# Layer-0 attention rows as 4 groups of 4 queries, upper queries first, k_stack loads split, and nine identity matmuls ahead of x

### What does this kernel compute?

```python
# per batch element; S = 256, D = 128, H = 16, dh = 8
xn = layernorm(x)
q, k, v = xn @ Wq.T + bq, ctx @ Wk.T + bk, ctx @ Wv.T + bv    # split into heads
Srel = skew(einsum('bhsd,ld->bhsl', q, Er))                   # entry [s, t] is q[s] . Er[t - s + S - 1]
attn = softmax(where(causal, (q @ k.T + Srel) / sqrt(dh), -inf))
x = x + attn @ v
x = x + moe_top2_of_16(layernorm(x))                          # layer-0 mixture of experts, gelu
x = x + decoder(layernorm(x), ctx)                            # self-attention, cross-attention, feed-forward
x = x + moe_top4_of_16_grouped(layernorm(x))                  # layer-1 mixture, silu, shared expert
```

### What was edited?

The 16 queries of a block are divided into 4 groups of 4, one for each group of 32 partitions. `wq_rep` and `rep_q` become a quarter as large; `rep` is 64 matmuls of 32 output rows and 64 columns in place of 16 of 128 and 256, and the relative term is 16 matmuls of 32 x 32 weights for each pair in place of 4 of 128 x 128. The pairs run with the upper half of the queries first (widths 160, 192, 224, 256), then the lower half (width 128 each, in place of 32, 64, 96, 128). The residual and norm are done for one tile of 128 queries at a time, the first of them between the last pairs. The turn of ctx has its own bank and is read by VectorE. The cross-attention keys and values are computed between pairs. Each load of `k_stack` is three loads, one for each of the three copies. Nine matmuls of the identity run before x arrives. The host tables (`cols`, `er`) follow the new order and are left out below.

```diff
+QUAD = 4
+SHIFTS = BLK // QUAD
+HALF = PAIRS // 2
+PAIR_ORDER = (*range(HALF, PAIRS), *range(HALF))
+RELW = SEQ - BLK + P
...
+WARM_START = 9
...
-    return ([("load", b, None), ("stat", b, "X"), ("wide", b, 0), ("wide", b, 1), ("norm", b, ("X", None)),
-             ("wide", b, 2), ("wide", b, 3), ("turn", b, None), ("q0", b, None)] + rep[0:4] + [("ctx", b, None)] + rep[4:6]
-            + [("k0", b, None)] + rep[6:8] + [("v", b, 0), ("v_aug", b, 0)] + rep[8:]
-            + [("pair", b, s) for s in range(PAIRS + 3)]
-            + [("x1", b, "attention"), ("stat", b, "X1"), ("k", b, 2), ("v", b, 2), ("norm", b, ("X1", None)),
-               ("split", b, "k"), ("v_aug", b, 2), ("turn", b, None), ("base", b, "X1"), ("route", b, 0)]
+    pairs = [("pair", b, i) for i in range(PAIRS + 3)]
+    return ([("load", b, None), ("stat", b, "X"), ("wide", b, None), ("norm", b, ("X", None)), ("turn", b, None), ("ctx", b, None),
+             ("q0", b, None)] + [("rep", b, h) for h in range(HEADS)] + [("k0", b, None), ("v", b, 0), ("v_aug", b, 0)]
+            + pairs[0:2] + [("k", b, 2), ("split", b, "k")] + pairs[2:4] + [("v", b, 2), ("v_aug", b, 2)] + pairs[4:PAIRS]
+            + [("x1", 1, "attention")] + pairs[PAIRS:PAIRS + 1] + [("stat", 1, "X1")]
+            + pairs[PAIRS + 1:PAIRS + 2] + [("norm", 1, ("X1", None)), ("turn", 1, None)] + pairs[PAIRS + 2:]
+            + [("x1", 0, "attention"), ("stat", 0, "X1"), ("norm", 0, ("X1", None)), ("turn", 0, None), ("base", b, "X1"),
+               ("route", b, 0)]
...
-        own_q = sb("own_q", [P, BLOCKS, HG, BLK])
+        own_q = sb("own_q", [P, BLOCKS, QUAD, HG, SHIFTS])
...
-        rep_q = hid[:, :, :, :].rearrange("p s c t -> p (s c t)").rearrange("p (a x) -> p a x", a=BLOCKS)
-        wq_rep = pT[:, 0:4, :].rearrange("p k t -> p (k t)").rearrange("p (h r d) -> p h r d", h=HEADS, r=BLK)
+        rep_q = hid[:, 0, :, :].rearrange("p c t -> p (c t)").rearrange("p (a h r) -> p a h r", a=BLOCKS, r=SHIFTS)
+        wq_rep = pT[:, 0, :].rearrange("p (h r d) -> p h r d", h=HEADS, r=SHIFTS)
...
-        REP_BANKS = (*R, H[0])
+        REP_BANKS, CTX_BANK = (R[0], R[1], H[0], M), R[2]
...
-            return 2 * BLK * (s + 1)
-        def pair_slot(s, hg, pos):
-            return 4 * (s % 2) + 2 * hg + pos
-        def pair_turns(s):
-            return [(s, 0, 0)] if s < PAIRS // 2 else [(2 * s - PAIRS // 2, 1, 0), (2 * s - PAIRS // 2 + 1, 2, 1)]
-        def pair_turns_before(s):
-            return s if s < PAIRS // 2 else 2 * s - PAIRS // 2
+            return P if s < HALF else 2 * BLK * (s + 1)
+        def pair_slot(i, hg, pos):
+            return 4 * (i % 2) + 2 * hg + pos
+        def pair_turns(i):
+            return [(2 * i, 1, 0), (2 * i + 1, 2, 1)] if i < HALF else [(i + HALF, 0, 0)]
+        def pair_turns_before(i):
+            return 2 * i if i < HALF else i + HALF
+        def pair_tile(q):
+            return 1 - q // 2
...
-                              ap=[[0, PARTS], [n, PARTS * DH], [1, n // 2]])
-                load(k_stack[:, a - 1, HEADS // 2 * half:HEADS // 2 * (half + 1), :], src, k_stacked[a - 1][half])
+                              ap=[[n, PARTS * DH], [1, n // 2]])
+                for copy in range(PARTS):
+                    rows_ = slice(PARTS * DH * copy, PARTS * DH * (copy + 1))
+                    load(k_stack[rows_, a - 1, HEADS // 2 * half:HEADS // 2 * (half + 1), :].rearrange("p h t -> p (h t)"), src,
+                         k_stacked[a - 1][half])
...
             g.memset(v_aug[:, :, :, :, :], 1.0).then_inc(const, 1)
+            g.wait_ge(ident_set, 1)
+            g.tensor_copy(idt_b[:, :], idt[:, :]).then_inc(causal_set, 1)
+            g.memset(causal[:, BLK:], CAUSAL).then_inc(causal_set, 1)
+            g.memset(p0_s[:, :, P:], 0.0).then_inc(p0_clear, 1)
             g.wait_ge(er_in, 16)
             g.tensor_scalar(er_s[:, :], er_s[:, :], SCALE, None, ALU.mult).then_inc(er_scaled, 1)
-            g.wait_ge(ident_set, 1)
-            g.tensor_copy(idt_b[:, :], idt[:, :]).then_inc(causal_set, 1)
             g.wait_ge(col_in, 16)
-            g.tensor_copy(causal[:, :], col[:, COL_CAUSAL:COL_CAUSAL + 2 * BLK]).then_inc(causal_set, 1)
-            g.memset(p0_s[:, :, :], 0.0).then_inc(p0_clear, 1)
+            g.tensor_copy(causal[:, 0:BLK], col[:, COL_CAUSAL:COL_CAUSAL + BLK]).then_inc(causal_set, 1)
...
                 for k in range(HG):
-                    t.done(act.activation(own_q[:, :, k, :], Y[:, 0:SEQ].rearrange("p (a r) -> p a r", r=BLK), ACT.Identity,
+                    t.done(act.activation(own_q[:, :, :, k, :], tokens, ACT.Identity,
                                           bias=col[:, COL_BQH + k:COL_BQH + k + 1], scale=col[:, COL_OWN + k:COL_OWN + k + 1]),
...
+            def turn_ctx():
+                pe.wait_ge(c_in, 16)
+                free(CTX_BANK)
+                for i in range(TILES):
+                    ins = pe.transpose(CTX_BANK[:, P * i:P * (i + 1)], C[:, i, :], idt[:, :])
+                ins.then_inc(ctx_turned, 1)
+                read_by(CTX_BANK, (ctx_read, 1))
...
-                bank_ = REP_BANKS[h // 2 % len(REP_BANKS)]
-                if h % 2 == 0:
+                bank_ = REP_BANKS[h // GROUP]
+                lo = BLOCKS * SHIFTS * (h % GROUP)
+                if h == 0:
+                    pe.wait_ge(wq_spread, 1)
+                if h % GROUP == 0:
                     free(bank_)
-                    pe.wait_ge(wq_spread, h // 4 + 1)
-                ins = pe.matmul(bank_[:, SEQ * (h % 2):SEQ * (h % 2 + 1)], wq_rep[:, h, :, :].rearrange("p r d -> p (r d)"),
-                                xT[:, :], start=True, stop=True)
-                if h % 2:
+                tokens = xT[:, :].rearrange("p (a g r) -> p a g r", g=QUAD, r=SHIFTS)
+                for g in range(QUAD):
+                    ins = pe.matmul(bank_[32 * g:32 * (g + 1), lo:lo + BLOCKS * SHIFTS],
+                                    wq_rep[:, h, :, :].rearrange("p r d -> p (r d)"), tokens[:, :, g, :], start=True, stop=True)
+                if h % GROUP == GROUP - 1:
                     ins.then_inc(rep_mm, 1)
                     read_by(bank_, (rep_ready, h + 1))
...
-                            pe.matmul(banks[hg][:, SEQ * pos:SEQ * pos + w], rep_q[:, a, P * hg:P * (hg + 1)], er_s[:, at:at + w],
-                                      start=pos == 0, stop=False)
+                            for g in range(QUAD):
+                                mine = slice(32 * g, 32 * (g + 1))
+                                pe.matmul(banks[hg][mine, SEQ * pos:SEQ * pos + w],
+                                          rep_q[mine, a, HG * hg:HG * (hg + 1), :].rearrange("p h r -> p (h r)"),
+                                          er_s[mine, at:at + w], start=pos == 0, stop=False)
                     for pos in range(2):
-                        hi = SEQ * pos + w
-                        lo = hi - BLK * (2 - pos)
+                        lo, hi = SEQ * pos + BLK * (2 * s + pos), SEQ * pos + w
                         for hg in range(2):
                             pe.matmul(banks[hg][:, lo:hi], idt_b[:, :], causal[:, 0:hi - lo], start=False, stop=False)
                     for pos in range(2):
                         for hg in range(2):
                             mine = slice(HG * DH * hg, HG * DH * (hg + 1))
                             ins = pe.matmul(banks[hg][:, SEQ * pos:SEQ * pos + w],
-                                            own_q[mine, 2 * s + pos, :, :].rearrange("p h r -> p (h r)"), k_nat[mine, 0:w],
+                                            own_q[mine, 2 * s + pos, :, :, :].rearrange("p g h r -> p (g h r)"), k_nat[mine, 0:w],
...
+                                weights = pT0[:, tile + tc, a0:a0 + 4, :].rearrange("p a (y g h r) -> p a y g h r", y=2, g=QUAD, h=HG)
+                                ins = pe.matmul(O[32 * c:32 * c + VCOL, P * group + lo:P * group + lo + 4 * BLK],
+                                                v_aug[:, 0, tc, head, :], weights[:, :, head // HG, :, head % HG, :],
+                                                start=tc == 0, stop=tc == tile)
...
-                        pe.wait_ge(k_stacked[a - 1][half], 16)
+                        pe.wait_ge(k_stacked[a - 1][half], 16 * PARTS)
...
             pe.wait_ge(ident_set, 1)
+            for _ in range(WARM_START):
+                pe.matmul(Y[:, 0:P], idt[:, :], idt[:, :], start=True, stop=True)
             pe.wait_ge(o_clear, 1)
...
-            def widen(k):
-                if k == 0:
-                    v.wait_ge(wq_in, 16)
-                heads = slice(GROUP * k, GROUP * (k + 1))
-                once = wa_s[:, W_Q[0], GROUP * DH * k:GROUP * DH * (k + 1)].rearrange("p (h d) -> p h d", d=DH)
-                t.done(v.tensor_copy(wq_rep[:, heads, :, :], once.unsqueeze(2).to_broadcast([P, GROUP, BLK, DH])), wq_spread)
+            def widen():
+                v.wait_ge(wq_in, 16)
```

(99 more changed lines are left out.)

76 lines of the change are left out of this document (36 added, 40 removed).

### Where does the old version spend its time?

One profiled execution on the slowest core, in us unless ns is written; L12 is line 12 of the kernel. 1 busy time (PEld: TensorE's weight loads), 2 busy tenths in 40 slices (PEclk: granted clock), 3 DMA queues, 4 the chain that ended last, 5 costly groups with the idle time before them and its releaser, 6 DMA issues.

```text
span 197.6 us, 3828 instructions; the slowest of 8 cores (194.8 to 197.6 us)
## 1 busy us (share of the span) xinstructions
PE 155.8 (79%) x1356; PEld 130.4 (66%) x1356; DVE 114.5 (58%) x407; ACT 96.2 (49%) x254; POOL 37.1 (19%) x51
## 2 busy tenths in 40 slices
PE   0798999997649999999395359988876976678765
PEld 0576998885538889999274257766754754667654
DVE  3278121643166155263489446995796876788573
ACT  3350333554233774520135528974896972338640
POOL 2799500000010000000990000000000000102342
PEclk9999658999785899999759958999999999589999
DMA  6999995000001110000002410000120000000000
GB/s 104 233 310 330 309 327 225 9 0 5 0 0 40 56 67 0 3 0 0 0 13 66 110 79 18 3 0 20 27 50 32 3 0 3 0 0 3 16 2 13
DMA packets 7071, 12.24 MB, mean 62 GB/s; under 512 B 2236, under 2 KB 4956, under 8 KB 6924
## 3 DMA queue, kind: packets, MB, share of 16 engines
q1 hardware_dynamic: 6764, 11.86, 20.5%
q10 hardware_dynamic: 288, 0.14, 0.2%
HBM read 11.07 MB, written 0.92 MB: 61 GB/s over the span
## 4 chain that ended last, share of the span: by engine, by line
PE 54%; DVE 18%; ACT 11%; DMA 10%; issue 6%; SPq 0%; POOL 0%; DVEq 0%; ACTq 0%
PE bank L1072 8%; PE bank L1084 7%; DMA q_half<-q_dram 6%; PE bank L895 6%; PE bank L905 4%; PE bank L919 4%; ACT soft L700 4%; PE bank L989 3%; PE bank L1112 3%; PE bank L977 2%; PE bank L1005 2%; ACT own_q L652 2%; DVE soft L1343 2%; PE bank L823 2%; DVE hid L1302 2%
## 5 line engine op out<-in xcount | busy, mean ns | idle before, releaser
L700 ACT ACTIVATE soft<-soft,nmax 128x256 f32<-128x256 f32 x64 | 28.2, 499 | 14.6 <-DVE nmax L1343 14.4
L1343 DVE CUSTOM_DVE_ANT_0 soft<-bank,mbias 128x256 f32<-128x256 f32 x64 | 24.0, 419 | 10.8 <-PE bank L977 10.7
L989 PE MATMUL bank<-idt,soft 128*128 128x128 f32 x128 | 21.0, 291 | 1.0 <-ACT soft L700 0.8
L668 ACT ACTIVATE soft<-bank,nmax 128x32 f32<-128x32 f32 (+7 forms) x32 | 9.5, 381 | 24.5 <-DVE nmax L1315 18.3
L989 PEld LDWEIGHTS bank<-idt,soft 128*128 128x128 f32 x128 | 15.8, 149 | 4.4 <-ACT soft L700 3.0
L1072 PE MATMUL bank<-xT,w_s 128*128 128x256 f32 x64 | 17.3, 428 | 0.0
L1315 DVE TENSOR_REDUCE nmax<-bank 128x2 f32<-128x64 f32 (+7 forms) x16 | 6.6, 453 | 18.4 <-PE bank L905 18.4
L823 PE MATMUL bank<-idt,ns 128*128 128x128 f32 x12 | 4.0, 383 | 15.1 <-DVE ns L1235 13.6
L422 POOL TENSOR_SCALAR w_s<-k_full,col 128x256 f32<-128x256 f32 x10 | 9.1, 930 | 34.9 <-PE bank L1084 34.9
L1072 PEld LDWEIGHTS bank<-xT,w_s 128*128 128x128 f32 x64 | 13.6, 220 | 2.2
L977 PE MATMUL bank<-k_stack,q_half 72*128 72x256 bf16 x44 | 8.9, 293 | 7.5 <-DMA q_half<-q_dram 6.7
(11 more groups left out here) (177 smaller groups left out, 333.7 us busy)
## 6 DMA issues: line engine op xcount, KB each, us to landing
w_s<-w_in SPq DMA_DIRECT2D x8, 512.0 KB, 12.1
wm_s<-wm_in SPq DMA_DIRECT2D x1, 1728.0 KB, 20.0
k_stack<-k_dram SPq DMA_DIRECT2D x4, 288.0 KB
row<-rows_in SPq DMA_DIRECT2D x1, 640.0 KB, 10.7
q_half<-q_dram SPq DMA_DIRECT2D x2, 288.0 KB
wf_s<-wf_in SPq DMA_DIRECT2D x1, 512.0 KB, 19.5
wa_s<-wa_in SPq DMA_DIRECT2D x1, 384.0 KB, 15.9
k_dram<-k_parts SPq DMA_DIRECT2D x6, 64.0 KB
```

What stands on the lines that cost most here:

```text
L668: t.done(act.activation(p0_s[:, k, 0:w], PAIR_BANKS[s % 2][hg][:, SEQ * pos:SEQ * pos + w], ACT.Exp, bias=nmax0[:, k:k + 1]), pair_exped)
L700: t.done(act.activation(p_s[:, m % 3, lo:hi], sc_s[:, m % 3, lo:hi], ACT.Exp, bias=nmax[:, m % HEADS, j:j + 1], scale=-1.0), exped)
L989: ins = pe.transpose(bank_[:, to:to + P], p_s[:, e % 3, lo:lo + P], idt[:, :])
L1343: t.done(v.tensor_tensor_reduce(sc_s[:, m % 3, lo:hi], score_bank(m)[:, lo:hi], add, -SCALE, BIG, ALU.add, ALU.min, nmax[:, m % HEADS, j:j ...
```

### How long did it take before?

| what | value |
|---|---|
| profiled execution: its own time, its span | 199.38 us, 197.6 us |
| spans of the 8 cores | 194.8 to 197.6 us |
| mean granted TensorE clock of the cores | 0.896 to 0.913 |
| busy share of the span: PE, DVE, ACT, POOL | 79%, 58%, 49%, 19% |
| chain that ended last: PE, DVE, ACT, DMA, issue | 54%, 18%, 11%, 10%, 6% |
| granted clock in 15-20, 20-25, 25-30, 30-35, 35-50 us | 1.00, 0.59, 0.50, 0.88, 1.00 |
| PE busy in the same five stretches | 4.03, 5.00, 5.00, 5.00, 13.70 us |
| granted clock and PE busy in 50-55 us | 0.66, 3.43 us |
| granted clock and PE busy in 55-60 us | 0.84, 2.20 us |
| granted clock and PE busy in 60-65 us | 0.50, 5.00 us |

### What was predicted before the run?

Up to the turned norm at 59 us it took a serial chain as the bound: spreading the queries, TensorE through eight pairs, a tail of engines taking turns. Sum: 199.4 - 7 (head) - 4 (tail) = 188.4 us, range 184 to 194.

### What happened to the run time?

New time over old: 0.940, so faster.

The changed kernel runs in 0.940 of the time before (95% interval 0.928 to 0.953), beside a median of 199.24 us before. The runs that the comparison uses took 186.36 and 188.74 us; two others (199.0 and 201.1 us), in which the clock of one die was held down, are left out of it. That is some 12 us less.

The account below looks back on a forecast made before the run.

Parts of the forecast that it names:

- The head: Start up to the first pair: a quarter of the columns to select, first pair near 12 us, 7 us gained.
- the own queries: Head: their chain (8.36 us plus 3.75) was to become the limit on the start of the first pair.
- The identity matmuls: Before x arrives: they should end TensorE's half speed in the early spreading matmuls; no separate size given.
- The pairs, even: TensorE's eight pairs: 2 us more streaming, about 1 us of cross-attention, 3 us back from the clock; together about even.
- The 3 us that the clock was to give back: Pairs, 20 to 30 us: wider first pairs without a gap before them avoid part of the half clock, 3 us back.
- The cross-attention products: Pairs: these products, now computed between pairs, add about 1 us.
- The wider relative and key products: Pairs: widths sum to 1344 in place of 1152 columns, about one sixth more streaming, 2 us.
- small products overlap: Pairs: four 32x32 matmuls on different rows and columns run together, costing no more than the one they replace.
- The tail: Last turns to turned norm, 12.9 us: half the turns and value products, one tile per short step, 4 us saved.
- The split of k_stack: Layer 1: may move the wait for the stacked queries either way; given nothing.
- The rival side: Pairs: no overlap or half clock adds 15 to 20 us, about 206 us; chance of slower by over 1% 0.06.

### Why the time was right and the account only in part

The main cause of the outcome is two gains of about equal size. The first pair starts 6.7 us earlier (19.7 to 13.0 us, median of the cores), 5.5 us of it without the identity matmuls, because the queries are spread with a quarter of the work. And the split of the k_stack loads takes about 5 to 6 us out of layer 1. With the split put alone into the kernel before, the time fell to 0.974 (0.967 to 0.982); with everything but the split, to 0.970 (0.963 to 0.977); both together give 0.940 (0.928 to 0.953). That the smaller spreading makes the head short is read from the rows (16 selections in 3.16 us in place of 7.0) and was not tried without the rest of layer 0's change.

The prediction was 188.4 us; the runs took 186.4 to 188.7. Its steps:

- The head, 7 us gained: right in size, 6.7. VectorE's 16 selections took 3.16 us, as estimated (3.2). Which work is the limit was missed: not the own queries on ScalarE (done at 11.85 us) but still VectorE, whose selections ended at 11.90 us with the natural keys behind them.
- The identity matmuls: that they end the slow start is right. The first product after x took 0.67 us with them on six of eight cores, 1.19 without. They move the first pair by 1.2 us and the end by nothing: without them the changed kernel took 0.940 of the time before, just as with them, and put alone into the kernel before they left it at 199.6 and 199.8 us, beside 198.2 to 201.0 without them. The 1.2 us are lost in the pairs. With them three cores ran at 0.76 to 0.82 of the clock from 13 to 20 us and the other five had pauses of 0.8 to 3.2 us in the pairs; without them the clock was at full on all eight up to 40 us, and one core paused, for 0.6 us. That the identity matmuls cause the pauses too isn't shown by one profile each.
- The pairs, even: this step failed. From the first product to the last the stage grew from 25.7 to 28.7 us (medians). The 3 us that the clock was to give back were right in size: the eight old pairs took 22.6 us on two cores whose clock stayed at full and 25.6 us or more at half. The cost set against them, 3 us, was too small. At full clock and without a pause the new stage took 27.0 us (three cores of the kernel without the identity matmuls), 4.4 us more than those 22.6. The cross-attention products took 1.1 us, as counted (1). The wider relative and key products, counted as 2 us, took only about 0.5: a new pair of width 128 is 1.0 us of relative and 0.7 us of key products, and the old pair of width 32 was 1.1 and 0.6. What was put at nothing is the wider causal mask, 1.1 us, and 1.8 us of turns and value products: the upper half of the queries, which has the most of them, was moved out of the tail and into this stage. The other 1.5 us, and more on the slowest core, went to two things that the prediction did not have: half clock in the first pairs and the pauses. That small products overlap is right: 16 of them at width 256 took 1.86 us, not 6.8.
- The tail, 4 us gained: right in kind, 2.4 us in size (12.1 to 9.8 us, medians). With the old order put back it was 11.6 to 13.2 us. The term that was too large is the saving of one tile in place of two: the norm's scaling fell from 0.61 to 0.36 us, but its two ScalarE steps stayed at 0.30 and 0.21, and the first tile's norm, now ahead of the second tile's turn, held that up by 0.8 us.
- The split of k_stack, "may move the wait either way; I give it nothing": this is the step that failed worst, by 5 to 6 us. The chain of waits before showed 8.3 us from the issue to the landing of the stacked queries, TensorE with nothing to do for up to 5.4 us of that, and a DMA share of 0.18 to 0.39 in all but one of the six microseconds around its end. The last of these, 0.18 to 0.19, are three of 16 engines, and the load's pattern begins with the three copies. The Trainium skill, "DMA: Bandwidth & Descriptors", section "Why a DMA increments its semaphore by 16 and not by 1", says that a DMA uses the largest number of engines up to 16 that divides the slowest dimension on both sides. By that rule, as an estimate, the joined load has 3 engines and each split one, with 24 rows outermost, 12. The measured shares, 0.19 x 16 = 3.0 engines joined and 0.42 to 0.66 split, agree with the first and do not contradict the second. With the loads split the landing took 3.4 us and the pause at most 1.4 us; with them joined again, 8.4 us and up to 5.9.

So the head was sized well, the pairs and the tail were put 5 us too low (-4 in place of +1), and layer 1 6 us too high. These two errors cancelled, by luck, and the sum came out within a microsecond of 187.6 us, the mean of the two runs. The rival side (small products that do not overlap, or a clock held at half through the pairs) did not happen.

### What carries over to other kernels?

Where the chain of waits shows a DMA of several microseconds with a DMA share of 0.2, read the outermost dimension of its access pattern: a broadcast of three copies ahead of everything keeps it on three engines, and three loads of one copy each cost 0.4 us more of issue and saved 5. Work that a new order takes out of a tail is paid in the stage ahead of it, unless that stage has room for it: here 1.8 us. A stage that is at half clock has its price written in the trace of any core on which the clock stayed up: here 22.6 us against 26 or 27. A stage that is bound by a chain of small steps gains from less work in the step that ends last (VectorE's selections), not from warming the engine that waits for it. Check a sum by its marks along the chain, not by its total: here two errors of 5 and 6 us hid each other.

### What did the runs show of the hardware?

- The granted clock in the records doesn't tell the speed of the first microseconds. It reads 1.00 from the start, yet before the change the first product after x (128 x 256) took 1.19 us at about 7 us on every core, and with the identity matmuls ahead of it 0.67 us on six of them.
- A wait of 4 to 5 us for a DMA costs more than itself: on core 4, after a pause of TensorE of 5.4 us in all, the clock was at half from about 113 us and TensorE went back to work at that speed, and with the wait cut to 0.8 us on that core it stayed at full. In the medians of the eight cores, splitting the loads shortened the pause by 3.5 us (4.2 to 0.7) and layer 1 by 6.
- Four products on different rows and columns of the array ran at once into the same PSUM bank, on different partitions of it: 16 of 256 columns in 1.86 us, where one by itself takes 0.43.
- TensorE that is put to work earlier can meet the half clock earlier. With nine identity matmuls from 1.5 us on, the clock from 13 to 20 us was 0.76 to 0.82 on three of eight cores; without them it was 1.00 on all eight, and the stage from first to last pair was 1.2 us shorter (medians 27.5 and 28.7 us), with fewer pauses as well.
- TensorE can stop for up to 3.1 us in the middle of one line's products with no wait recorded. On six cores it stopped ahead of the last two records of the fifth pair's key products, on two of them also in the second pair's small products. With the k_stack loads joined it stopped at the same two places, for up to 2.3 us. What it waits for stays open.
